# Cross-attention with a table-decoded feed-forward: one-hots in nine wide blocks in place of sixteen, and two rooms for 16-bit indices

### Which function is being tuned?

```python
def _ghost_linear(x, idx, lut):          # idx: 688x256, 688x256, 256x688, int32
    w = lut[idx]
    return jnp.einsum('bsh,oh->bso', x, w)

q, k, v = fq_sym(q, -1), fq_sym(k, -1), fq_sym(v, 2)     # rounded to 127 steps
attn = fq_unsigned(softmax(q @ k.T))                     # rounded to 255 steps
x = x + tanh(g_xattn[0]) * ((attn @ v) @ Wp + bp)        # q from layernorm(x)
h = silu(_ghost_linear(ln(x), gate_idx, lut)) * _ghost_linear(ln(x), up_idx, lut)
x = x + tanh(g_ffn[0]) * _ghost_linear(h, down_idx, lut)
```

### Which lines change?

The blocks of one-hots become wider: 14, 14 and 15 groups of 128 columns for each of the first two matrices, and two chunks of rows (2048 columns, the last 1408) for the third. A block holds three or four pieces, and its four entries are shared out over as many units (two, one and one, or one each). The pieces, 30 in all, keep their size. The chunks in which the repeated indices arrive follow the blocks: the first is 1792 columns in place of 1280. By the schedule that the program works out, a piece of the first two matrices is decoded three units after the one in which its number comes up for the comparisons, in place of two, and the last piece in unit 34 in place of 32; the third score buffer comes in with unit 38 as before, and the `L` banks are the same ones as `S` was. The 16-bit indices have two rooms, so the third matrix waits until the first is in DRAM.

```diff
-    MG = 2 * PG
-    MARKS = [(m, a * P, min(MG, GS - a) * P) for m in range(2) for a in range(0, GS, MG)] + \
-            [(2, f * DG * P, DG * (P if f < FCH - 1 else FR)) for f in range(FCH)]
+    BG = ((0, 14), (14, 28), (28, GS))
+    BF = ((0, 2), (2, 4), (4, FCH))
+    rows_of = lambda f: P if f < FCH - 1 else FR
+    MARKS = [(m, a * P, (b - a) * P) for m in range(2) for a, b in BG] + \
+            [(2, a * DG * P, DG * sum(rows_of(f) for f in range(a, b))) for a, b in BF]
...
-    CHUNKS = ((0, MG * P, 3 * MG * P, IC), (0, 2 * MG * P, IC), (0, FCH // 2 * DG * P, IC))
+    CHUNKS = ((0, 14 * P, 28 * P, IC), (0, 28 * P, IC), (0, 4 * DG * P, IC))
...
+    of_block = lambda b: [q for q in range(NP) if PIECES[q][4] == b]
+    def entries_with(i):
+        block = of_block(PIECES[i][4])
+        k = block.index(i)
+        return range(-(-k * VP // len(block)), -(-(k + 1) * VP // len(block)))
...
-    TRIPLE = max(DECODE_AT) // 2 * 2 + 6
+    TRIPLE = max(DECODE_AT) // 2 * 2 + 4
...
-        idx16 = sb("idx16", [P, MATS, IW], bf16)
+        idx16 = sb("idx16", [P, 2, IW], bf16)
...
+                if m >= 2:
+                    act.wait_ge(kept[m - 2], 16)
+                nc.scalar.copy(idx16[:, m % 2, :], idx_sb[m]).then_inc(s["idx16_ready"], 1)
...
-                    n = VP // len(of_block)
-                    mark_places(block, range(of_block.index(PIECE_AT[u]) * n, (of_block.index(PIECE_AT[u]) + 1) * n))
+                    mark_places(PIECES[PIECE_AT[u]][4], entries_with(PIECE_AT[u]))
```

More of the change, by code:

```diff
@@ L70, in gated_cross_attention_and_lut_ffn @@
     JG = DG // 2
-    PIECES = [(m, a, min(PG, GS - a), P, m * -(-GS // MG) + a // MG, a % MG * P) for m in range(2) for a in range(0, GS, PG)] + \
-             [(2, (f, j), JG, rows, 2 * -(-GS // MG) + f, j * rows) for f in range(FCH) for rows in (P if f < FCH - 1 else FR,)
-              for j in range(0, DG, JG)]
+    PIECES = [(m, g, min(PG, b - g), P, m * len(BG) + k, (g - a) * P)
+              for m in range(2) for k, (a, b) in enumerate(BG) for g in range(a, b, PG)] + \
+             [(2, (f, j), JG, rows_of(f), 2 * len(BG) + k, (f - a) * DG * P + j * rows_of(f))
+              for k, (a, b) in enumerate(BF) for f in range(a, b) for j in range(0, DG, JG)]
     NP = len(PIECES)
-    CHUNKS = ((0, MG * P, 3 * MG * P, IC), (0, 2 * MG * P, IC), (0, FCH // 2 * DG * P, IC))
+    CHUNKS = ((0, 14 * P, 28 * P, IC), (0, 28 * P, IC), (0, 4 * DG * P, IC))
     SPREADS = {3: (1, 0), 7: (1, 1), 12: (2, 0), 18: (2, 1)}
@@ L80, in gated_cross_attention_and_lut_ffn @@
     UNIT_OF = {i: u for u, i in PIECE_AT.items()}
+    of_block = lambda b: [q for q in range(NP) if PIECES[q][4] == b]
[3 more added lines that the diff above has]
+        return range(-(-k * VP // len(block)), -(-(k + 1) * VP // len(block)))
     DECODE_AT = {}
     for piece in range(NP):
-        ready = max(UNIT_OF[q] for q in range(NP) if PIECES[q][4] == PIECES[piece][4]) + 1
+        ready = max(UNIT_OF[q] for q in of_block(PIECES[piece][4])) + 1
         DECODE_AT[max([ready] + [u + 1 for u in DECODE_AT])] = piece
@@ L286, in buffer_before @@
             return u - 2 if u < TRIPLE else u - 3
+        L = [score_buffer(u) for u in (NU - 2, NU - 1, NU - 3)]
         DEEP = TRIPLE // 2
@@ L304, in yT_bank @@
         def yT_bank(p):
-            return S[2][:, 2 * GU_W:2 * GU_W + C] if p == NT - 2 else AT
+            return L[2][:, 2 * GU_W:2 * GU_W + C] if p == NT - 2 else AT
         def turned_bank(u, b):
@@ L311, in turned_bank @@
             first = 0 if i and b < BLK // 2 else 2 * GU_W
-            return S[i][:, first:first + 2 * GU_W].bitcast(u16)
+            return L[i][:, first:first + 2 * GU_W].bitcast(u16)
         def ffn_bank(p, g):
@@ L319, in ffn_bank @@
                 return AT.rearrange("p (a n) -> p a n", a=2)
-            return S[min(g, 2)][:, first:first + 2 * (b - a) * P].rearrange("p (a n) -> p a n", a=2)
+            return L[min(g, 2)][:, first:first + 2 * (b - a) * P].rearrange("p (a n) -> p a n", a=2)
         def last_group(c):
@@ L325, in down_bank @@
         def down_bank(p):
-            return S[0][:, 0:C] if p == NT - 2 else B[:, 0:C]
+            return L[0][:, 0:C] if p == NT - 2 else B[:, 0:C]
         def decode_bank(i):
@@ L393, in keep_indices @@
                 sp.dma_start(idx_dram[m, :, :].rearrange("a b -> (a b)").rearrange("(p n) -> p n", p=P),
-                             idx16[:, m, :]).then_inc(kept[m], 16)
+                             idx16[:, m % 2, :]).then_inc(kept[m], 16)
             def spread_indices(m, c):
@@ L617, in indices_to_16_bits @@
                 act.wait_ge(in_idx[m], 16)
-                nc.scalar.copy(idx16[:, m, :], idx_sb[m]).then_inc(s["idx16_ready"], 1)
+                if m >= 2:
+                    act.wait_ge(kept[m - 2], 16)
+                nc.scalar.copy(idx16[:, m % 2, :], idx_sb[m]).then_inc(s["idx16_ready"], 1)
             def norm_x(tiles):
@@ L945, in beside @@
                 if u in PIECE_AT:
-                    block = PIECES[PIECE_AT[u]][4]
-                    of_block = [q for q in range(NP) if PIECES[q][4] == block]
-                    n = VP // len(of_block)
-                    mark_places(block, range(of_block.index(PIECE_AT[u]) * n, (of_block.index(PIECE_AT[u]) + 1) * n))
+                    mark_places(PIECES[PIECE_AT[u]][4], entries_with(PIECE_AT[u]))
             split_biases()
```

### What did one profiled run look like?

One profiled execution on the slowest core, in us unless ns is written; L12 is line 12 of the kernel. 1 busy time (PEld: TensorE's weight loads), 2 busy tenths in 40 slices (PEclk: granted clock), 3 DMA queues, 4 the chain that ended last, 5 costly groups with the idle time before them and its releaser, 6 DMA issues. The chain is left out here.

```text
span 285.7 us, 7178 instructions
## 1 busy us (share of the span) xinstructions
PE 240.5 (84%) x2662; PEld 172.3 (60%) x2662; DVE 245.3 (86%) x510; ACT 206.9 (72%) x388; POOL 152.8 (54%) x287
## 2 busy tenths in 40 slices
PE   6998129756965969888999999999999999979996
PEld 6753016544754656556567558667656656758975
DVE  3798998996999999979899899899899989995513
ACT  0544067865865677789989979989997999995333
POOL 1568281792378544697385376457448534444430
PEclk9999555997898689999999999999999999999999
DMA  7659999997979956689999999999999999996001
GB/s 255 206 178 223 233 287 236 243 196 132 203 131 166 217 97 128 122 154 148 262 174 184 244 196 253 189 210 191 178 250 193 232 189 188 229 162 149 18 3 37
DMA packets 164502, 52.04 MB, mean 182 GB/s; under 512 B 159346, under 2 KB 162548, under 8 KB 164468
## 3 DMA queue, kind: packets, MB, share of 16 engines
q1 hardware_dynamic: 161888, 49.49, 87.8%
q10 hardware_dynamic: 2580, 2.10, 2.2%
HBM read 9.63 MB, written 2.11 MB: 41 GB/s over the span
## 5 line engine op out<-in xcount | busy, mean ns | idle before, releaser
L858 DVE TENSOR_SCALAR_CACHE_REDUCE ctxT_sb<-S 128x1024 f16<-128x1024 f32 x128 | 152.5, 1218 | 11.0 <-PE S L1070 10.4
L673 ACT ACTIVATE work<-S,ebias 128x1024 uint16<-128x1024 f32 x80 | 88.7, 1111 | 26.6 <-DVE ctxT_sb L858 26.2
L1070 PE MATMUL S<-keysT,qT 64*128 64x512 f16 x256 | 52.4, 409 | 31.2 <-ACT work L673 21.3
L673 ACT ACTIVATE spread<-S,ebias 128x1024 uint16<-128x1024 f32 x48 | 53.1, 1111 | 3.0 <-DVE ctxT_sb L858 2.9
L1070 PEld LDWEIGHTS S<-keysT,qT 64*128 64x128 f16 x256 | 12.2, 93 | 51.6 <-ACT work L673 28.7
L847 DVE TENSOR_SCALAR marks<-spread,group_sb 128x1280 bf16<-128x1280 bf16 (+2 forms) x64 | 36.5, 614 | 2.4 <-PE S L1177 2.3
L547 POOL TENSOR_TENSOR vT<-vT 128x256 f32<-128x256 f32 x21 | 15.3, 728 | 41.6 <-ACT vT L708 41.6
L1177 PE MATMUL S<-pickers,marks 128*128 128x96 bf16 (+1 forms) x536 | 33.1, 225 | 0.5
L1177 PEld LDWEIGHTS S<-pickers,marks 128*128 128x128 bf16 (+1 forms) x536 | 29.1, 109 | 3.6 <-issue 2.7
L523 POOL TENSOR_TENSOR parts<-parts 128x160 f32<-128x160 f32 (+3 forms) x30 | 14.6, 488 | 29.3 <-ACT parts L682 29.3
L1140 PE MATMUL B<-yT,wg 128*128 128x128 f32 x144 | 25.2, 297 | 1.7 <-ACT yT L695 0.9
(11 more groups left out here) (172 smaller groups left out, 436.0 us busy)
## 6 DMA issues: line engine op xcount, KB each, us to landing
spread<-idx_dram SPq DMA_DIRECT2D x2, 640.0 KB, 6.2
idx_dram<-idx SPq DMA_DIRECT2D x3, 344.0 KB, 5.5
ctxT_sb<-ctxT SPq DMA_DIRECT2D x2, 512.0 KB, 4.0
out<-x_sb SPq DMA_DIRECT2D x8, 128.0 KB, 2.1
x_sb<-x ACTq DMA_DIRECT2D x1, 896.0 KB, 13.1
spread<-idx_dram SPq DMA_DIRECT2D x1, 768.0 KB, 4.8
spread<-idx_dram SPq DMA_DIRECT2D x1, 736.0 KB, 6.4
wg<-idx SPq DMA_DIRECT2D x1, 688.0 KB, 7.1
```

What stands on the lines that cost most here:

```text
L673: nc.scalar.activation(probs[pair_buffer(p)][:, j, :], score_buffer(u)[:, :], ACT.Exp, bias=ebias[u % 3][:, :], scale=-1.0, accum_out=psum ...
L858: nc.vector.tensor_scalar(junk[:, u % 2, :], score_buffer(u)[:, :], math.log(PMAX), None, ALU.add, ALU.min, accum_out=ebias[u % 3][:, :]). ...
L1070: last = nc.tensor.matmul(score_buffer(u)[:, c * HALF:(c + 1) * HALF], qT[t % 2][c * R:(c + 1) * R, h, :], keysT[c * R:(c + 1) * R, h, :], ...
```

### How long did it take before?

| | |
|---|---|
| median of three runs | 287.28 us |
| the profiled execution | 287.43 us, span 285.7 us |
| granted TensorE clock, mean | 0.934 of full |
| VectorE busy | 245.3 us, 86% |
| TensorE matmuls busy | 240.5 us, 84% |
| ScalarE busy | 206.9 us, 72% |
| GpSimd busy | 152.8 us, 54% |
| one-hots on VectorE (L847) | 64 instructions, 36.5 us |

### Faster or slower?

Faster: a run takes 2.7% less time than it did.

The changed kernel took 280.54 us (median of 4 runs, 278.96 to 283.07) against 288.03 us for the kernel before in the same comparison. The ratio is 0.9734, 95% interval 0.9688 to 0.978. The profiled execution took 281.66 us, with a span of 279.9 us.

What follows compares the result with a forecast made beforehand. VectorE was taken to set the pace in units 1 to 34 of the attention loop. Terms -8.3 + 2.8 + 1 = -4.5 us gave 282.8 us, 8 times in 10 between 279.8 and 285.8.

Steps and rivals of the forecast that it cites:

- 28 fewer comparisons: Attention loop, units 1 to 34: 36 comparison instructions on VectorE replace 64, saving 4.9 to 9.1 us, probably near 6.
- a wait that goes: VectorE's longest wait, for a block decoded in the same unit: decoding a unit ahead saves up to 2.3 us more.
- kept back by other engines: Light units of the uneven share: ScalarE and TensorE set the pace, keeping back perhaps a third of 8 us, 2.8 us.
- later decodes: Last two pieces decoded in units 33 and 34, not 31 and 32, where feed-forward work begins: about 1 us lost.
- The 0.175 us of the prediction: Fixed cost of a VectorE comparison: an undisturbed 1280-column one took 505 ns, 330 ns of it columns, leaving 175 ns.

### Why was the prediction right in its direction and too small?

The prediction forecast 282.8 us, a gain of 4.5 us, from four terms: about 6 us saved by 28 fewer comparisons, 2.3 us by a wait that goes, 2.8 us of this kept back by other engines, and 1 us lost to later decodes. The kernel took 280.54 us against 288.03, ratio 0.9734 (0.9688 to 0.978), a gain of 7.5 us, inside the stated range. Three terms held, the first of them with a price of one comparison that was picked from a wide range (4.9 to 9.1 us), and the fourth, which was to give 2.8 us back, did not. All of them act in the first 38 of the 128 units, a unit being one head of one tile of 128 rows, with one row maximum on VectorE.

**The main cause: 28 fewer comparisons on the engine that sets the pace.** The prediction put the fixed cost of one at 0.175 us and the term near 6 us. With the wide blocks kept and 28 of the comparisons cut in halves, so that 64 are issued again over the same columns, the kernel took 285.52 us in place of 280.54: 5.0 us, or 0.18 us a piece, two thirds of the gain by the medians. (By the ratios of each to the kernel before, 0.9878 and 0.9734, it is 4.1 us, or 0.15 us a piece, a little over half.) How that comes about is read from the moment at which the next row maximum starts. With GpSimd idle, two comparisons of 1024 columns in the kernel before:

```profile
97.43 0.87 DVE L847 TENSOR_SCALAR marks<-spread,group_sb 128x1024 bf16<-128x1024 bf16 x2
98.22 1.22 DVE L858 TENSOR_SCALAR_CACHE_REDUCE ctxT_sb<-S 128x1024 f16<-128x1024 f32 x1
```

and one of 2048 in the changed kernel:

```profile
94.95 0.74 DVE L863 TENSOR_SCALAR marks<-spread,group_sb 128x2048 bf16<-128x2048 bf16 x1
95.61 1.21 DVE L874 TENSOR_SCALAR_CACHE_REDUCE ctxT_sb<-S 128x1024 f16<-128x1024 f32 x1
```

The same columns hold the queue for 0.79 and for 0.66 us, so an undisturbed comparison more costs 0.13 us, and 28 of them 3.6 us. (The 0.175 us of the prediction came from whole durations, which overlap the start of the next instruction by 0.08 us.) What is left of the 5.0 us is put down to the comparisons beside which GpSimd works. That is inferred, as no run took GpSimd away. In the kernel before, the four comparisons of 384 columns that stood in one unit took 2.50 us beside GpSimd, where two undisturbed ones took 0.55. The Trainium skill, page "VectorE: DVE Perf Modes", section "The TRN2 errata", says that such operations pay a fixed latency per instruction, about 150 cycles of a 0.96 GHz clock in its own measurement, an estimate of 0.156 us. The rows here lie on either side of it, 0.13 us in the queue and 0.18 us in the kernel as a whole.

**The wait for a decode in the same unit.** In the kernel before, VectorE waited 2.32 us between the row maxima of units 10 and 11 for a block of one-hots to be decoded. The prediction took up to 2.3 us for it. Room for a third block of one-hots in the kernel before, and nothing else, moved the later units forward by 2.3 us in the trace (285.18 us measured, against 288.46 us for the kernel before on that chip). The term was right. It is the second cause, smaller than the first.

**The later decodes.** About 1 us was to be lost since the last two pieces are decoded in units 33 and 34. The starts of the row maxima show 0.93 us lost at units 35 and 36, where the wait of VectorE for the scores grew from 1.34 to 1.96 us and from 0.23 to 0.54 us:

```profile
114.78 1.22 DVE L874 TENSOR_SCALAR_CACHE_REDUCE ctxT_sb<-S 128x1024 f16<-128x1024 f32 x1 [0.54 <-PE S L1083]
...
117.97 1.22 DVE L874 TENSOR_SCALAR_CACHE_REDUCE ctxT_sb<-S 128x1024 f16<-128x1024 f32 x1 [1.96 <-PE S L1083]
```

**The step that failed: a third of the saving kept back in the light units.** The prediction said that in units with only one comparison ScalarE and TensorE would set the pace, which would keep 2.8 us. They do not. From unit 0 to unit 38 the two kernels read (length, then busy us of PE, PEld, DVE, ACT, POOL), before:

```profile
37.49:127.92 90.43, 67.97 (x931) 48.91 (x931) 83.23 (x159) 65.50 (x123) 53.48 (x100) 0.84 0.84 174
```

and after:

```profile
38.00:120.73 82.73, 66.69 (x931) 47.88 (x931) 76.52 (x131) 65.31 (x123) 57.13 (x97) 0.83 1.02 195
```

With the wide blocks and 64 comparisons, 28 of them the second half of one, it reads

```profile
38.11:126.00 87.89, 68.56 (x931) 49.15 (x931) 82.48 (x161) 65.57 (x123) 53.21 (x97) 0.78 0.94 181
```

From the kernel before to the changed one the stretch is 7.70 us shorter. VectorE does 6.71 us less work in it (83.23 - 76.52), and its idle time falls from 7.20 to 6.21 us. That idle time lost the wait of 2.3 us and gained 1.3 us ahead of the row maxima; 0.93 of the 1.3 is the loss at units 35 and 36 just told, which leaves 0.4 us for everything that was to cost 2.8. The number of comparisons alone (64 against 36 in the wide blocks) took 5.96 us off VectorE's work (82.48 - 76.52) and added 0.8 us to its idle time (5.41 against 6.21), so at most this 0.8 us of it was kept back. The light units were light only in comparison: the row maximum, one comparison and the next row maximum follow each other without a gap (94.95, 95.61), 1.80 us a unit, and from unit 14 to unit 33 VectorE waits for no scores as long as 0.15 us, while ScalarE in the 80 us from 38 to 118 still waited 13.8 us for row maxima. The prediction had no row for its 2.8 us; the row that it did have, ScalarE at 4.96 and TensorE at 4.13 of 8 us in the kernel before, spoke for room.

The sum with the sizes found, from unit 0 to unit 38 of the profiled executions: -6.0 (VectorE's work, by the number) - 0.75 (VectorE's work, by the rest of the change, 83.23 against 82.48) - 2.3 (wait) + 0.9 (later decodes) + 0.4 (other waits) = -7.7 us, where the medians give -7.5 and the start of the last unit -6.9 (-7.4 from the start of unit 0, which came 0.5 us late). So the forecast missed by the term kept back, and by the 0.75 us for which it had no term. Of this, about 0.5 us is in three instructions that have nothing to do with the comparisons (the scale of the queries, 1.1 us before, 0.5 us with 64 comparisons and 0.6 us after); why they became shorter was not isolated. About 0.2 us is in the comparisons (36.5 us busy before, 36.3 us with 64 in the new blocks), so it brought little that the short ones no longer stand four in one unit. The two rooms for indices were tried only together with wide blocks for the third matrix alone: the kernel then took 287.46 us, ratio 0.9983 (0.9943 to 1.0022), and nothing in its trace belongs to them.

### What carries over to other kernels?

When an engine has no gaps in a stage, count its instructions there as well as its columns: as long as that engine stays the one without gaps, nearly the whole fixed cost of every one taken away comes back, here 0.13 us undisturbed and 0.15 to 0.18 us on average. Before taking a discount for "the others will set the pace then", read how busy they are in that very stage. Here ScalarE was busy 65.3 of 82.7 us and TensorE 66.7 even afterwards, and at most 0.8 of 6.0 us was kept back. And in a ring of buffers look for the one block whose release falls into the unit in which it is needed: a single such place cost 2.3 us.

### What did the runs show of the hardware?

A comparison on VectorE can take much longer beside GpSimd. With 64 comparisons in the wide blocks, four of 896 columns took 1.53 us with GpSimd idle and 2.39 us with GpSimd at work beside them all. One of 2048 columns took 0.74 us alone (at 94.95 us) and 1.48 us where GpSimd had started an instruction of 1.05 us just before it:

```profile
83.90 1.48 DVE L863 TENSOR_SCALAR marks<-spread,group_sb 128x2048 bf16<-128x2048 bf16 x1
```

```profile
83.79 1.05 POOL L516 TENSOR_SCALAR qparts<-qq 128x1024 f16<-128x1024 f32 x1
84.92 0.98 POOL L519 TENSOR_TENSOR qparts<-qq,qparts 128x256 f16<-128x256 f32 x1
```

GpSimd's instruction ends at 84.84, and the comparison 0.54 us later at 85.38. Where the comparison started first, it was GpSimd's instruction that became longer. In the changed kernel one that started 0.27 us into a comparison of 2048 columns took 0.79 us, where the same one with no comparison beside it took 0.46 us; the comparison took its undisturbed 0.74 us:

```profile
98.78 0.74 DVE L863 TENSOR_SCALAR marks<-spread,group_sb 128x2048 bf16<-128x2048 bf16 x1
99.05 0.79 POOL L539 TENSOR_TENSOR wd<-parts 128x128 f32<-128x128 f32 x1
...
104.75 0.46 POOL L539 TENSOR_TENSOR wd<-parts 128x128 f32<-128x128 f32 x1
```

GpSimd as a whole was busy 57.13 us between units 0 and 38 with the longer comparisons, in place of 53.21 us with 28 of them cut in halves, in 97 instructions both times. This fits what the Trainium skill, page "SBUF — State Buffer", section "Who interferes with whom", says: VectorE in its two-port modes and GpSimd take a shared pair of ports one at a time, and the second waits until the first has finished. No run here took GpSimd away to show it. It would explain why the comparisons took 30.2 us in 36 instructions, 0.84 us on average, where undisturbed ones took 0.58 us (1408 columns) and 0.74 us (2048 columns).
